# Four layers of gated attention on one core: layer 3's attention by pairs of heads in two row groups, values still and probabilities moving

## What was changed

A unit stays one head of one query tile, but the order is by pairs of heads: 32 rounds of two units, the two heads that share 128 rows of keys. The three score products of both heads alternate, the even head in rows 0 to 63, the odd one in rows 64 to 127, each into its own bank. The exponential also gives the row sum. The values are now the loaded operand (64 columns) and the turned probabilities move (128 columns); the even head's result goes to PSUM partitions 0 to 63, the odd head's to 64 to 127, so that the output comes out turned and the transposes before the projection are gone. Instead the reciprocals of the sums are spread over PSUM by 16 matmuls a tile pair and multiplied in. Keys and queries are split into parts once for four units. Projection, norm, router and feed-forward run per batch (two tiles), the gate by a tanh instead of an exponential and reciprocals. Four buffers of turned probabilities instead of two; four stores instead of eight.

```diff
-UNITS3 = [(t, h, 1, 512) for t in range(NT) for h in range(NH3)]
+UNITS3 = [(2 * b + s, 2 * c + k, 1, 512) for b in range(NB) for c in range(4) for s in range(2) for k in range(2)]
+ROUNDS3, TAIL3 = N3 // 2, 12
+def _batch3(r, behind):
+    b, late = divmod(r - 9 - behind, 8)
+    return b if late == 0 and 0 <= b < NB else None
...
+            def latent_exps(u):
...
+                act.wait_ge(min_ready, u + 1)
+                act.wait_ge(probsT_ready, u - 1)
...
+                nc.scalar.activation(PR[:, u % 2, :], SC[u % 2], ACT.Exp, bias=smin[:, u % 2, 0:1], scale=-1.0,
+                                     accum_out=sums3[:, b % 2, j:j + 1]).then_inc(probs_ready, 1)
...
+            def latent_minimum(u):
+                dve.wait_ge(scores_ready, u + 1)
+                dve.wait_ge(probs_ready, u - 1)
+                nc.vector.tensor_reduce(smin[:, u % 2, 0:1], SC[u % 2], AX.X, ALU.min).then_inc(min_ready, 1)
...
+            def finished_batch(r):
...
+                    nc.vector.reciprocal(rinv3[:, b % 2, :], sums3[:, b % 2, :]).then_inc(rinv_ready, 1)
...
+                        ins = nc.vector.tensor_tensor(sg[:, s, :], OB[s], spread[:, s, :], ALU.mult)
...
+            def latent_gate(t):
...
+                link(nc.vector.scalar_tensor_tensor(spread[:, 0, s], spread[:, 0, s], 1.0, bank[:, 0:S],
+                                                    ALU.add, ALU.mult))
+                nc.vector.tensor_tensor(spread[:, 1, s], bank[:, S:2 * S], spread[:, 0, s], ALU.mult) \
+                    .then_inc(misc_emptied_v, 1)
...
-                    r = DH3 * (h % 2)
-                    g = i // 2
-                    pe.wait_ge(pair_lo, 2 * g + 2)
-                    (k_hi, k_lo, _), (q_hi, q_lo, _) = pair(g)
-                    nc.tensor.matmul(bank, q_hi[r:r + DH3], k_hi[r:r + DH3], start=True, stop=False)
-                    nc.tensor.matmul(bank, q_hi[r:r + DH3], k_lo[r:r + DH3], start=False, stop=False)
-                    ins = nc.tensor.matmul(bank, q_lo[r:r + DH3], k_hi[r:r + DH3], start=False, stop=True)
...
-                        a = (DH3 + 1) * (NH3 * (4 * (t // 2) + k) + h)
-                        ins = nc.tensor.matmul(OB[h // 4][:, 65 * (h % 4):65 * (h % 4) + WIDE], pt,
-                                               arenaB[:, a:a + WIDE], start=(k == 0), stop=(k == 3))
...
+            def latent_scores(r):
+                g, s = r // 2, r % 2
+                (k_hi, k_lo, _), (q_hi, q_lo, _) = chunk(g)
+                rows, q = (slice(0, DH3), slice(DH3, P)), slice(P * s, P * s + P)
+                pe.wait_ge(pair_lo, 2 * g + 2)
+                for step, (lhs, rhs) in enumerate(((q_hi, k_hi), (q_hi, k_lo), (q_lo, k_hi))):
+                    for k in range(2):
+                        u = BASE[3] + 2 * r + k
+                        if step == 0:
+                            pe.wait_ge(probs_ready, u - 1)
+                        ins = nc.tensor.matmul(SC[u % 2], lhs[rows[k], q], rhs[rows[k], :],
+                                               start=(step == 0), stop=(step == 2))
+                        if step == 2:
+                            ins.then_inc(scores_ready, 1)
+
+            def latent_weigh(r):
...
+                for j in range(4):
+                    for k in range(2):
+                        ins = nc.tensor.matmul(OB[s][DH3 * k:DH3 * k + DH3, P * c:P * c + P],
+                                               VX[:, 4 * b + j, 2 * c + k, 0:DH3],
+                                               turned_probs(u + k)[:, P * j:P * j + P],
+                                               start=(j == 0), stop=(j == 3))
...
+            def spread_sums(b):
...
+                            ins = nc.tensor.matmul(bank[DH3 * k:DH3 * k + DH3, P * c:P * c + P],
+                                                   rinv3[:, b % 2, j:j + 1].to_broadcast([P, DH3]), ident[:],
+                                                   start=True, stop=True)
...
+            def latent_attention():
+                for r in range(ROUNDS3 + TAIL3):
+                    if r == 1:
+                        keep_busy(6, OB[0])
+                    if r < ROUNDS3:
+                        latent_scores(r)
+                    if 1 <= r <= ROUNDS3:
+                        for k in range(2):
+                            turn_probs(3, 2 * (r - 1) + k)
+                    if _batch3(r, 0) is not None:
+                        spread_sums(_batch3(r, 0))
+                    if 2 <= r < ROUNDS3 + 2:
+                        latent_weigh(r - 2)
+                    finished_batch(r)
```

More of the change, by code:

```diff
@@ L128, in _plan_misc @@
         m.append((f"vl.{t}", "AV"[t % 2]))
-    for i in range(N3 + WEIGH + 13):
-        m.extend((f"{name}.{_tile3(i, behind)}", who) for behind, name, who in STEPS3 if _tile3(i, behind) is not None)
+    for r in range(ROUNDS3 + TAIL3):
+        for behind, names in ((0, "rb.0 rb.1"), (1, "wo3"), (3, "ln9"), (4, "router3 uv.0"), (5, "uv.1"), (8, "sT"),
+                              (9, "y3")):
+            b = _batch3(r, behind)
+            for name in names.split() if b is not None else ():
+                name, _, t = name.partition(".")
+                m.append((f"{name}.{2 * b + int(t)}" if t else f"{name}.{b}", "A" if name in ("rb", "ln9", "sT") else "V"))
     return m
@@ L196, in build @@
         closed = kf
+        spread = qkf[:, 0, :].rearrange("p (s w) -> p s w", s=2)
+        PT_more = qkf[:, 1, :].rearrange("p (s w) -> p s w", s=2)
         def k_swapped(c):
@@ L570, in _ @@
                     sp.dma_start(k_swapped(c)[p:p + HALF], KT3[q:q + HALF, c, :, 0:S]).then_inc(swapped[c], 16)
[L571 to L574, removed]
+            for b in range(NB):
+                emptied(sp, f"y3.{b}")
+                sp.dma_start(out[rows_of(b), :].rearrange("(t p) d -> p t d", p=P), x[:, 2 * b:2 * b + 2, :]) \
+                    .then_inc(out_stored, 16)
+            sp.wait_ge(out_stored, 16 * NB)
         @block.gpsimd
@@ L712, in expert_rows, with rest_of_chunk @@
-                nc.gpsimd.tensor_tensor(Sx[:, 0, 0:256].rearrange("p (e r) -> p e r", e=E),
-                                        w.rearrange("p (e r) -> p e r", e=E),
+                nc.gpsimd.tensor_tensor(Sx[:, 0, s].rearrange("p (e r) -> p e r", e=E),
+                                        spread[:, 1, s].rearrange("p (e r) -> p e r", e=E),
                                         bc(cw[:, t, :], 32), ALU.mult).then_inc(s3_ready, 1)
-            def rest_of_pair(g):
-                for k, (hi, lo, raw) in enumerate(pair(g)):
+            def rest_of_chunk(g):
+                for k, (hi, lo, raw) in enumerate(chunk(g)):
@@ L719, in rest_of_pair @@
                     pool.wait_ge(pair_hi, 2 * g + k + 1)
                     nc.gpsimd.tensor_tensor(lo, raw, hi.bitcast(F32), ALU.subtract).then_inc(pair_lo, 1)
[L722 to L728, removed]
+            rest_of_chunk(0)
@@ L731, in _ @@
+            for r in range(ROUNDS3 + TAIL3):
+                if r % 2 == 0 and r // 2 + 1 < ROUNDS3 // 2:
+                    rest_of_chunk(r // 2 + 1)
+                if _batch3(r, 2) is not None:
+                    root(_batch3(r, 2))
+                for k in range(2):
+                    if _batch3(r, 6 + k) is not None:
+                        expert_rows(2 * _batch3(r, 6 + k) + k)
         @block.scalar
@@ L770, in copy_probs, with round_chunk @@
                     nc.scalar.activation(PT[:, u % 2, :], TP[u % 2], ACT.Copy).then_inc(probsT_copied["A"], 1)
-            def round_pair(g):
+            def round_chunk(g):
                 if g >= 2:
-                    act.wait_ge(scores_ready, BASE[3] + 2 * (g - 1))
-                for hi, _, raw in pair(g):
+                    act.wait_ge(scores_ready, BASE[3] + 4 * (g - 1))
+                for hi, _, raw in chunk(g):
                     nc.scalar.activation(hi, raw, ACT.Copy).then_inc(pair_hi, 1)
[L779 to L804, removed]
@@ new lines, in latent_copy @@
+            def latent_copy(u):
+                act.wait_ge(probsT_ready, u + 1)
+                act.wait_ge(pv_done, u - 3)
+                nc.scalar.activation(turned_probs(u), TP[u % 2], ACT.Copy).then_inc(probsT_copied["A"], 1)
+            def finished_batch(r):
+                b = _batch3(r, 0)
+                if b is not None:
+                    if b >= 1:
+                        act.wait_ge(s3_ready, 2 * b)
+                    for s in range(2):
+                        take(f"rb.{2 * b + s}", spread[:, s, :])
+                b = _batch3(r, 8)
+                if b is not None:
+                    if b >= 1:
+                        filled(act, f"y3.{b - 1}")
+                    take(f"sT.{b}", Sx[:, 1, :])
+                b = _batch3(r, 4)
+                if b is not None:
+                    bank = filled(act, f"ln9.{b}")
+                    nc.scalar.activation(xnT[:, rows_of(b)], bank[:, 0:S], ACT.Copy).then_inc(misc_emptied_a, 1)
```

(131 more changed lines are left out.)

246 lines of the change are left out of this document (109 added, 137 removed).

## The program it belongs to

```python
# layer 3, attention (x: the context; latents: layer-normed x)
q = (ln @ Wq).reshape(b, m, h, d)
k_x, v_x = split(xn @ Wkv); k_l, v_l = split(ln @ Wkv)
k_x = rope_rotate_k(k_x)
k = jnp.concatenate([k_x, k_l], axis=2)
v = jnp.concatenate([v_x, v_l], axis=2)
attn = jax.nn.softmax(jnp.einsum('bhid,bhjd->bhij', q * scale, k), axis=-1)
out = jnp.einsum('bhij,bhjd->bhid', attn, v) @ Wo
# layer 3, feed-forward
logits = x @ gate_w
topv, topi = jax.lax.top_k(logits, 2); w = softmax(topv)
s = silu(x @ Wu[e]) * (x @ Wv[e])
out = sum over the two best e of w[e] * (s[e] @ Wo[e])
# around them
x = x + tanh(g_xattn[3]) * attention;  x = x + tanh(g_ffn[3]) * feed_forward
```

## Where the time went without the edit

| | |
|---|---|
| median of the runs | 813.49 us |
| profiled execution's own time / span | 818.44 us / 816.5 us |
| TensorE matmul busy | 741.1 us (91%) |
| TensorE weight load busy | 584.9 us (72%) |
| VectorE busy | 561.7 us (69%) |
| ScalarE busy | 424.2 us (52%) |
| GpSimd busy | 235.2 us (29%) |
| mean granted TensorE clock | 0.922 |
| chain that ended last | PE 61%, DVE 16%, issue 7%, DMA 6%, ACT 4% |

### One profiled run, no edit

How to read it: one execution, slowest core, us unless ns; L and a number is a source line. 1 busy time by engine, 2 the same in 40 slices (tenths; PEclk the granted TensorE clock), 3 DMA queues, 4 the chain that set the end, 5 groups by cost and what they waited for, 6 DMA issues and landing times.

```text
span 816.5 us, 13522 instructions
## 1 busy us (share of the span) xinstructions
PE 741.1 (91%) x4386; PEld 584.9 (72%) x4386; DVE 561.7 (69%) x1644; ACT 424.2 (52%) x885; POOL 235.2 (29%) x282
## 2 busy tenths in 40 slices
PE   6787999899999989888899988797999999999994
PEld 5467899778777866767798876575436777777772
DVE  6345689587999753776899974583483476666664
ACT  3556777377666632331366635681455554545541
POOL 3214121343444411102000011382254344344422
PEclk8688999799999996999899996896899999999995
DMA  4897997736121000000500010510400000000000
GB/s 129 267 305 230 260 303 224 200 77 207 66 84 46 1 26 0 1 1 13 169 2 1 2 72 27 202 58 0 103 1 1 2 1 4 4 4 4 4 4 7
DMA packets 45472, 63.59 MB, mean 78 GB/s; under 512 B 6210, under 2 KB 26778, under 8 KB 44250
## 3 DMA queue, kind: packets, MB, share of 16 engines
q1 hardware_dynamic: 45402, 62.72, 25.2%
HBM read 44.28 MB, written 16.32 MB: 74 GB/s over the span
## 4 chain that ended last, share of the span: by engine, by line
PE 61%; DVE 16%; issue 7%; DMA 6%; ACT 4%; POOL 3%; SPq 2%; DVEq 0%; POOLq 0%; ACTq 0%
PE ps L1697 7%; PE ps L1725 7%; PE ps L1717 6%; PE ps L1811 6%; PE ps L1813 5%; PE ps L1812 5%; DMA relpos<-arenaB 4%; PE ps L1686 3%; DVE PT L1133 2%; PE ps L1687 2%; PE ps L1688 2%; DVE Sx L1118 1%; DVE hl L1368 1%; PE ps L1858 1%; PE ps L1857 1%
## 5 line engine op out<-in xcount | busy, mean ns | idle before, releaser
L760 ACT ACTIVATE PR<-Sx,smin 128x256 f32<-128x256 f32 (+1 forms) x264 | 102.3, 447 | 56.5 <-DVE smin L1118 56.3
L1717 PE MATMUL ps<-v,PT 128*128 128x96 f32 x768 | 104.6, 281 | 7.9 <-DVE PT L1133 7.9
L1697 PE MATMUL ps<-in_front,PR 128*128 128x128 f32 x656 | 105.9, 285 | 1.9 <-ACT PR L760 1.8
L1717 PEld LDWEIGHTS ps<-v,PT 128*128 128x128 f32 x768 | 97.4, 199 | 11.7 <-DVE PT L1133 11.5
L1697 PEld LDWEIGHTS ps<-in_front,PR 128*128 128x128 f32 x656 | 75.0, 144 | 27.5 <-issue 22.5
L1133 DVE COPY PT<-ps 128x512 f32<-128x512 f32 x132 | 90.3, 684 | 4.0 <-PE ps L1697 3.5
L760 ACT ACTIVATE PR<-ps,smin 128x512 f32<-128x512 f32 x64 | 43.9, 687 | 80.8 <-DVE smin L1124 80.2
L632 POOL TENSOR_TENSOR wl<-ring,wh 128x256 fp32r<-128x256 f32 x64 | 56.5, 888 | 87.0 <-ACT wh L843 87.0
L1124 DVE TENSOR_REDUCE smin<-ps 128x1 f32<-128x512 f32 x64 | 43.3, 678 | 50.6 <-PE ps L1688 50.3
L1811 PE MATMUL ps<-xh,wh 128*128 128x512 f32 x160 | 66.2, 414 | 4.1 <-ACT PT L894 4.1
L601 POOL TENSOR_TENSOR rstd<-veps,mhalf 128x4 f32<-128x4 f32 x16 | 16.4, 1027 | 181.6 <-DVE veps L1054 181.6
(11 more groups left out here) (313 smaller groups left out, 1520.9 us busy)
## 6 DMA issues: line engine op xcount, KB each, us to landing
relpos<-arenaB SPq DMA_DIRECT2D x48, 256.0 KB, 4.4
arenaB<-relpos SPq DMA_DIRECT2D x48, 256.0 KB, 4.2
arenaA<-cwd SPq DMA_DIRECT2D x16, 512.0 KB, 5.4
ring<-in_f_dram SPq DMA_DIRECT2D x24, 256.0 KB, 3.8
arenaA<-qpd SPq DMA_DIRECT2D x24, 192.0 KB
arenaA<-kpd SPq DMA_DIRECT2D x24, 192.0 KB
ring<-in_g_dram SPq DMA_DIRECT2D x16, 128.0 KB, 2.8
qpd<-ring SPq DMA_DIRECT2D x8, 192.0 KB, 2.9
```

Source lines behind the costliest of these rows:

```text
L760: ins = nc.scalar.activation(PR[:, u % 2, k * w:(k + 1) * w], src[:, k * w:(k + 1) * w], ACT.Exp, bias=smin[:, u % 2, k:k + 1], scale=-1.0)
L1697: ins = nc.tensor.transpose(TP[u % 2][:, P * k:P * k + P], PR[:, u % 2, P * k:P * k + P], ident[:])
L1717: ins = nc.tensor.matmul(OB[grp % 2][:, 9 * hh:9 * hh + WIDE], pt, v9[:, a:a + WIDE], start=(jt == 0), stop=(jt == last))
```

## Measured

The edit saved 5.3% of the run time.

The changed kernel takes 770.50 us (median of 4 runs, 768.85 to 773.20) against 812.39 us before (810.17 to 819.75): a ratio of 0.947 with an interval of 0.941 to 0.954. The profiled execution took 770.81 us, its span is 769.0 us. Layer 3, from its first scores to the end, shrank from 197.8 to 156.2 us in the two traces, 41.6 us, which is the whole difference of the medians (41.9). The two spans differ by 6 us more because this one profiled execution came to layer 3 that much earlier (612.9 us for 618.7), with work that the change leaves alone; in the traces of the nine kernels of this document layer 3 begins anywhere from 609.8 to 619.7 us.

What follows compares the result with a forecast made beforehand. TensorE would stop bounding layer 3; the loop of scores, two minima, second exponential and hand-overs would: 32 rounds of 3.6 us, 115, plus 17 of chores make 132, 37 less, so 813.5 becomes about 776 us, range 755 to 804.

Steps and rivals of the forecast that it cites:

- the condition of the gain: TensorE, layer 3: if a pair's matmuls overlap in different halves, scores stay near 0.9 us, values fall to about 1.
- the other outcome: Layer 3: fp32 matmuls in different halves don't overlap; round about 5.4 us, some 820 us; slower by over 1% 0.07.
- TensorE no longer bounds the round: Layer 3 rounds: with overlap TensorE needs 2.7 us for two units, less than the loop's 3.6 us.
- The size of the loop: Layer 3 round: scores 0.9, two minima of 0.68, second exponential 0.69, hand-overs about 0.6; 3.6 us, 32 of them 115.
- hand-overs: Layer 3 loop: about 0.6 us of each 3.6 us round.
- The chores: Work of finished tiles between layer 3's rounds on TensorE: some 17 of 19 us stay, now also spreading row sums.
- The sum: Layer 3 rounds: 115 us of loop and some 17 of chores make 132 us, 37 less than 168.6.
- The tail: Kernel's end, 28 us: hardly changes; cheaper gating, but two tiles at once in every step and a longer start.
- the cheaper gate: Tail: gating gets cheaper, with two long reciprocals a tile gone; no separate size given.
- two tiles in each step: Tail: two tiles at once in every step, set against the cheaper gating; no separate size given.
- The fall in the new gaps: TensorE's clock falls in the new gaps, doing much the same as some 820 us; slower by over 1% 0.07.

## Review

### Why the prediction was right, and where some of its terms were off

**The cause.** The change made the kernel 5.3% faster (770.5 us against 812.4), and 85 to 90% of that is overlap on TensorE: the two heads of a pair have their scores in different row halves of the array and their values in different column halves. With all else of the change kept and both heads put into the same halves, the kernel took 809.6 us, only 0.6% below the kernel before as timed beside it (814.8 us). The traces separate it without the spread of the layers ahead: from the first scores to the last it is 169.1 us before the change, 125.9 in the changed kernel, and 162.6 in the changed kernel without different halves. So the halves give 36.7 of 43.3 us. In the traces six score products take 0.90 us in different halves and 1.58 in the same, sixteen value passes 1.0 and 1.89. These tests move the operands' or the results' partitions along with the half, and so don't tell the array itself from the reads and writes of those partitions.

With only the scores in the same half the kernel took 790.6 us, with only the values 789.5 us. From the first scores to the last they took 15.6 and 15.7 us more than the changed kernel, together 31 and not 36.7. What is missing fits the room that TensorE had: a bare round's work grew by 0.68, 0.88 and with both by 1.56 us, the rounds without chores by 0.45, 0.64 and 1.32, each time some 0.24 less. Either loss alone first fills that room, and both together fill it only once. That the whole times seem to add up (20.1 and 19.0 us against 39.1) is chance; they carry several microseconds of spread from the layers ahead.

**Whether fp32 and fp32r matmuls overlap in different halves.** The forecast took this as the condition of the gain, and put the other outcome at 820 us. The condition held. The same-half kernel shows that the other outcome would have been 810 us, with a bare round of 4.5 us where the forecast had 4.8. The Trainium skill says that matmuls placed in different parts of the array run concurrently (TensorE: Matmul & The Clock Gate, Part 3: Packing small matmuls). It gives its gains for tiles of 32 rows or columns, and this trace agrees for tiles of 64 rows with fp32r operands and for tiles of 64 columns with fp32 ones.

**TensorE no longer bounds the round.** Right, but narrowly. The forecast had 2.7 us of TensorE work a round against a loop of 3.6; measured are 2.94, since the transposes took 1.03 us and not 0.8, against some 3.2. The room is a quarter of a microsecond and not 0.9. With half of the value products left out, 0.4 us of TensorE work less in each round, the time fell by 2.7 us, within the spread of the runs, the rounds took 124.4 us from the first scores to the last instead of 125.9, and the rounds without chores went from 3.18 to 3.14 us. With the values at 1.51 us instead of 1.0, merely by doing one head's four products before the other's, the round was TensorE's again (3.43 us) and the time 778.1 us.

**The size of the loop.** The forecast took 0.9 for scores, two minima, an exponential and 0.6 for hand-overs, 3.6 us. The path was nearly right, and the hand-overs were too large. In the trace they are 0.04, 0.12 and 0.14 us, 0.3 in all, and the two minima take 1.29 us together: from one odd head's scores to the next it is 3.2 us where both heads' scores start together. In the rounds without chores it is mostly 3.14 us, and there another path ends last in six of nine: the even head's exponential waits for TensorE's transposes, so that the loop is scores, transposes, two exponentials. The split operands, which GpSimd delivers for every second round, hold back the even head's scores but never the odd head's, and set nothing. The shortest rounds, 2.94 us, are TensorE's own work after a round with chores and not the loop. 32 rounds are 102 us and not 115.

**The chores.** The forecast kept 17 us of chores between the rounds. This term was too small: the 31 steps between the 32 rounds take 125.3 us, 98.6 of them at 3.18, so chores hold 27 us. Eight rounds with a batch's chores take 35.2 us where eight bare ones take 25.4, 9.7 us a batch of two tiles, against 7.4 before the change (two tiles at 22.4 us each, less sixteen units at 2.34). Doing them per two tiles doesn't shorten them on TensorE: in the same-half kernel, where TensorE is busy for 156.7 of 158 us, they cost 8.4 us, of which 1.8 are the new spread of the sums. The rest, over a microsecond a batch, is TensorE waiting. Its program is in order, and in the round of the router it stands until ScalarE, after two exponentials and a copy, has emptied the turned norm (1.3 us before the router's load at 662.2 us).

The sum also has a small slip in counting. The 168.6 us before hold 63 steps between 64 units, so that the chores were 21 us and not 19, while the 132 us count 32 rounds where from first to last scores there are 31 steps.

The two errors, 13 us too much and 10 us too little, nearly cancel: 102 and 27 are 129 us, against the forecast's 132, each with one round more than the 125.3 us measured from first to last scores. That is 43 us less than the 168.6 before; 37 less was forecast, 776 us for the measured 770.5. So close a number is luck: what the experiments confirm is the mechanism, overlap and then the loop, and not the terms.

**The tail.** Said to be hardly changed. From the start of the last score product to the end it is 30.3 us after and 28.6 before, one trace each; variants of the changed kernel with the same tail took 28.6 to 30.3. So the forecast holds within that spread, and neither a gain from the cheaper gate nor a loss from two tiles in each step is shown.

### What to carry to other kernels

Where a contraction or an output has only 64 rows, try first to put independent matmuls into the two halves of the array: here it halved scores and values and gave 37 of the 43 us that layer 3's rounds lost. Work out the next bound before counting the gain: here the loop through VectorE and ScalarE took over only a quarter of a microsecond below TensorE, and halving the values' work once more brought some 1.5 us. Scores and transposes are different, since they are part of that loop. When two operands are waited for, look at which consumer is on the loop: the even head's wait for split operands was the scores' longest and set nothing. To undo an overlap in a test, put both matmuls into the same half; turning the program's order back can leave the overlap where it is.

### What the runs showed of the hardware

The order of the program mattered little between row halves here. With all three products of one head written before the three of the other, the second head's first matmul started at 655.09 us, before the first head's second (655.15) and third (655.38), and the kernel took 769.3 us, no more than with alternating products (770.5). The Trainium skill has matmuls start and end in the order of the program (TensorE: Matmul & The Clock Gate, Part 3, "What overlaps and what doesn't"); the starts in this trace differ from that, and the measurement decides.

It has a limit. With eight passes of one head before eight of the other, in different column halves, the sixteen took 1.51 us, against 1.0 when they alternate and 1.89 in the same half; the second head's first pass started with the first head's fifth, ahead of three more. With the scores it had only two products to get ahead of, the first head's second and third, and did so. Both would fit a limit in how far TensorE starts ahead of the program's order; whether it is that or a property of column halves wasn't tried.

Through layer 3's rounds the granted clock was at full (1.00) in the two main traces and in six of the seven variants, with matmuls side by side as well as in a row. The fall in the new gaps that the forecast feared did come once, in the trace of the kernel with half of the value products. There TensorE was busy for half of the three microseconds before 727 us, and by 730 us it ran at half clock, the lower of its two levels (length, then PE, PEld, DVE, ACT, POOL busy, granted clock, DMA):

```profile
724.00:727.00 3.00, 1.50 (x17) 1.12 (x15) 1.77 (x3) 2.21 (x6) 1.39 (x2) 1.00 0.00 0
727.00:730.00 3.00, 3.00 (x14) 1.55 (x15) 0.21 (x1) 0.00 (x0) 0.00 (x0) 0.81 0.00 0
730.00:732.00 2.00, 2.00 (x12) 1.67 (x12) 1.39 (x3) 1.02 (x3) 0.00 (x0) 0.50 0.00 0
```

Eight transposes took 1.97 us there instead of 1.09, and the step from that round to the next 5.14 us, where the same step of the changed kernel took 4.08. One trace doesn't show how often this happens; that the gaps were the cause is likely but was argued from the order in time alone.
